# Four edits in the last two layers of an eight-layer kernel: lagged double norm, mixing projected ahead, leaner sorted routing, layer scale folded into weights

### What is the reference?

```python
x = x + ternary_ffn(layernorm(x))
x = x + L3_attn(layernorm(x))              # in it:
    normed = layernorm(x, ln1_g, ln1_b)
    r = normed @ Wr + br;  alpha = sigmoid(r[..., 0:1])
    halt = sigmoid(r[..., 1:2] + step_bias[step])          # three steps
    xs, z = split(normed @ Win_ssm)
    ssm = silu(conv4(xs)) * sigmoid(z) @ Wout_ssm
    attn = attention(normed) @ Wout * sigmoid(normed @ Wgate)   # 16 heads of 8, sequences of 256
    blended = ls1 * ((1 - alpha) * ssm + alpha * attn)
    moe = sum of 2 of 8 experts, weights topp / (sum(topp) + 1e-8), on layernorm(x + blended)
    out = weighted sum over the steps of (x + blended + ls2 * moe)  + x
x = x + L3_ffn(layernorm(x))               # router, 2 of 8 experts, softmax over the two weights
```

### What was edited?

- The two norms are made beside the ternary layer by `TwiceNorm`: the second norm's variance is worked out on POOL from the first's (v/(v+eps)); its stages lag one and two blocks behind the layer's matmuls.
- `phase_mix_inputs` projects two blocks ahead with doubled buffers; the gate's, the router's and the output's scalings move to ACT, the add of `ssm` to POOL; the router's weights get five columns, the fifth for 1 - alpha; `ls1` is multiplied once into `wssm` and into the attention's output weight, and the halting weights are made once at the end.
- `Dispatch`: the running count is added by a fifth matmul instead of DVE, the row names are written by POOL in the attention, and the softmax weights are made once for all tiles inside the sorted loops instead of for each block.
- The blend of the attention loses the add of `ssm` and the multiplication by `ls1`.

```diff
+class TwiceNorm(Norm):
+
+
+    lag = (1, 1, 2)
+
+    def __init__(self, k, bank, scale, shift, once):
+        super().__init__(k, 4, bank, scale=scale, shift=shift)
+        self.once = once
+        self.mv2, self.vare2, self.rstd2, self.twice, self.var2 = k.carve((2, 4, 2), (2, 4), (2, 4), (2, 4), (4,),
+                                                                          base=k.scr[:, 4000:4100])
+
+    def stats(self, dve, it):
+        k, mv = self.k, self.mv2[:, it % 2, :, :]
+        for j in range(4):
+            dve.bn_stats(k.stats[:, j, :], self.rows(it, j))
+        dve.drain()
+        for j in range(4):
+            dve.bn_aggr(mv[:, j, :], k.stats[:, j, :])
+        dve.drain()
+        dve.tensor_scalar_add(self.vare2[:, it % 2, :], mv[:, :, 1], LN_EPS).then_inc(self.e["var_ready"].sem, 1)
+
+    def pool_rstd(self, pool, it):
+
+        pool.wait_ge(self.e["var_ready"].sem, self.e["var_ready"].at(it))
+        half, rstd = self.k.neghalf[:, 0:4], self.rstd2[:, it % 2, :]
+        pool.tensor_tensor(rstd, self.vare2[:, it % 2, :], half, ALU.pow)
+        pool.drain()
+        pool.tensor_tensor(self.var2, self.mv2[:, it % 2, :, 1], rstd, ALU.mult)
+        pool.drain()
+        pool.tensor_tensor(self.var2, self.var2, rstd, ALU.mult)
+        pool.drain()
+        pool.tensor_scalar(self.var2, self.var2, LN_EPS, None, ALU.add)
+        pool.drain()
+        pool.tensor_tensor(self.var2, self.var2, half, ALU.pow)
+        pool.drain()
+        pool.tensor_tensor(self.twice[:, it % 2, :], self.var2, rstd, ALU.mult).then_inc(self.e["rstd_ready"].sem, 1)
+
+    def normalise(self, dve, it):
+        k, h = self.k, it % 2
+        dve.wait_ge(self.e["rstd_ready"].sem, self.e["rstd_ready"].at(it))
+        if it:
+            dve.wait_ge(self.e["turned"].sem, self.e["turned"].at(it - 1))
+        for j in range(4):
+            ins = dve.tensor_scalar(k.xn[:, j, :], self.rows(it, j), self.mv2[:, h, j, 0:1], self.twice[:, h, j:j + 1],
+                                    ALU.subtract, ALU.mult)
+        ins.then_inc(self.e["xn_ready"].sem, 1)
+        for j in range(4):
+            dve.tensor_scalar(self.once[:, it * 4 + j, :], self.rows(it, j), self.mv2[:, h, j, 0:1],
+                              self.rstd2[:, h, j:j + 1], ALU.subtract, ALU.mult)
+        dve.drain()
+        xb = k.X[:, 4 * it:4 * it + 4, :]
+        dve.tensor_tensor(xb, xb, self.once[:, 4 * it:4 * it + 4, :], ALU.add)
+        dve.drain()
+
+
+def staged_by(lag, order, eng, n, body, late):
+
+    for it in range(n + max(lag)):
+        def stages(it=it):
+            for s in order:
+                if 0 <= it - lag[s] < n:
+                    late(it - lag[s], s)
+        if it < n:
+            body(it, stages)
+        else:
+            stages()
...
+        if lag:
+
+            staged_by((2,), (0,), pe, NBLK, lambda it, stages: body(it, lambda s: stages() if s == 0 else None), late)
+        else:
+            over_staged(pe, NBLK, body, late, 2)
 
...
+        if lag:
+            staged_by(lag, (2, 0, 1), dve, NBLK, lambda it, stages: stages(), late)
+        else:
+            over_staged(dve, NBLK, body, late, 3)
...
 
-                sort.send(pool, b // 2 - 2, b % 2)
+                sort.name(pool, b // 2 - 2, b % 2)
+                sort.send(pool, b // 2 - 2, b % 2, range(2))
             if has(b + 1):
                 combined(b + 1, 0)
+            if sort and b >= 4:
+                sort.send(pool, b // 2 - 2, b % 2, range(2, 4))
...
-            if s == 5 and routed(b) is not None:
-                sort.exps(act, routed(b))
...
-            if s == 6 and sort and b >= 4 and b % 2 == 0:
-                sort.name_second(dve, b // 2 - 2)
             if s == 7 and routed(b) is not None:
                 sort.places(dve, routed(b), count)
-                sort.weigh(dve, routed(b))
             if s == 1 and has(b + 2):
                 low(b + 2)
...
+    e = k.signals(NBLK, xz_ready=1, nat_in=1, z_gate=1, g_gate=1, r_biased=1, r_kept=1, conv_ready=1, conv_gate=1, ssm_in=1,
+                  ssm_out=1, ssm_read=1)
+    c, sg, zg, u, share, wr, br, hl = k.carve((2, 512), (512,), (2, 512), (2, 512), (32, 5), (5,), (5,), (3, 32))
+    router_set = k.sem("router_set")
+    wo = attention_buffers(k)[3]
...
+        def project(it):
+            wait(pe, "conv_ready", it - 1)
+            pe.matmul(ps[:, 0, :], w["win"][:, 0:P], k.XT[:, cols(it)], start=True, stop=True)
+            wait(pe, "z_gate", it - 1)
+            pe.matmul(ps[:, 1, :], w["win"][:, P:2 * P], k.XT[:, cols(it)], start=True,
+                      stop=True).then_inc(e["xz_ready"].sem, 1)
+
+        def natural(it):
+            wait(pe, "g_gate", it - 1)
+            wait(pe, "r_biased", it - 1)
+            for j in range(4):
+                x = k.XT[:, BLK * it + j * P:BLK * it + j * P + P]
+                pe.matmul(ps[:, 2, j * P:(j + 1) * P], x, w["wgate"], start=True, stop=True)
+                ins = pe.matmul(ps[:, 3, 5 * j:5 * j + 5], x, wr, start=True, stop=True)
+            ins.then_inc(e["nat_in"].sem, 1)
+
+        def mix(it):
+            wait(pe, "ssm_in", it)
+            wait(pe, "ssm_read", it - 1)
+            for j in range(4):
+                ins = pe.matmul(ps[:, 4, j * P:(j + 1) * P], u[:, it % 2, j * P:(j + 1) * P], w["wssm"], start=True, stop=True)
+            ins.then_inc(e["ssm_out"].sem, 1)
+
+        for it in range(-2, NBLK):
+            if there(it + 2):
+                project(it + 2)
+                natural(it + 2)
+            if there(it):
+                mix(it)
+
+    def act(act):
+        def gates(it):
+            wait(act, "xz_ready", it)
+            wait(act, "ssm_in", it - 2)
+            act.activation(zg[:, it % 2, :], ps[:, 1, :], ACT.Sigmoid).then_inc(e["z_gate"].sem, 1)
+            wait(act, "nat_in", it)
+            act.activation(gate[:, tl(it), :], tiles4(ps[:, 2, :]), ACT.Sigmoid).then_inc(e["g_gate"].sem, 1)
+            wait(act, "r_biased", it)
+            act.activation(share[:, tl(it), :], share[:, tl(it), :], ACT.Sigmoid).then_inc(e["r_kept"].sem, 1)
+
+        def conv_gate(it):
+            wait(act, "conv_ready", it)
+            wait(act, "ssm_in", it - 1)
+            act.activation(sg, c[:, it % 2, :], ACT.Sigmoid).then_inc(e["conv_gate"].sem, 1)
+
+        def share_of(it):
+            wait(act, "g_gate", it)
+            wait(act, "r_kept", it)
+            for t in range(4 * it, 4 * it + 4):
+                act.activation(gate[:, t, :], gate[:, t, :], ACT.Copy, scale=share[:, t, 0:1])
+
+        def keep(it):
+            wait(act, "ssm_out", it)
+            for j in range(4):
+                t = 4 * it + j
+                ins = act.activation(ssm[:, t, :], ps[:, 4, j * P:(j + 1) * P], ACT.Identity, scale=share[:, t, 4:5])
+            ins.then_inc(e["ssm_read"].sem, 1)
+
+        for it in range(-1, NBLK):
+            if there(it + 1):
+                gates(it + 1)
+            if there(it + 1):
+                conv_gate(it + 1)
+            if there(it):
+                share_of(it)
+                keep(it)
...
+        for it in range(NBLK):
+            wait(pool, "ssm_read", it)
+            pool.tensor_tensor(xp[:, tl(it), :], xp[:, tl(it), :], ssm[:, tl(it), :], ALU.add)
...
+        dve.tensor_copy(wr[:, 0:1], w["wr"][:, 0:1])
+        dve.tensor_copy(wr[:, 1:4], w["wr"][:, 1:2].broadcast_to([P, 3]))
+        dve.tensor_scalar(wr[:, 4:5], w["wr"][:, 0:1], -1.0, None, ALU.mult)
+        dve.tensor_copy(br[:, 0:1], w["br"][:, 0:1])
+        dve.tensor_tensor(br[:, 1:4], w["br"][:, 1:2].broadcast_to([P, 3]), w["sb"], ALU.add)
+        dve.tensor_scalar(br[:, 4:5], w["br"][:, 0:1], -1.0, None, ALU.mult)
+        dve.tensor_tensor(w["wssm"], w["wssm"], w["ls1"], ALU.mult)
+        dve.tensor_tensor(wo, wo, w["ls1"], ALU.mult)
+        dve.drain().then_inc(router_set, 1)
+
+        def conv(it):
+            wait(dve, "xz_ready", it)
+            wait(dve, "ssm_in", it - 2)
+            dve.drain()
+            conv_taps(dve, two(c[:, it % 2, :]), two(ps[:, 0, :]), w["cw"], w["cb"])
             dve.drain().then_inc(e["conv_ready"].sem, 1)
 
...
+        def biased(it):
+            wait(dve, "nat_in", it)
+            dve.tensor_tensor(share[:, tl(it), :], ps[:, 3, 0:20].rearrange("p (j n) -> p j n", n=5), row4(br, 4),
+                              ALU.add).then_inc(e["r_biased"].sem, 1)
+
+        def gated(it):
+            wait(dve, "conv_gate", it)
+            dve.tensor_tensor(c[:, it % 2, :], c[:, it % 2, :], sg, ALU.mult)
             dve.drain()
...
+            wait(dve, "z_gate", it)
+            wait(dve, "ssm_out", it - 2)
+            dve.tensor_tensor(u[:, it % 2, :], c[:, it % 2, :], zg[:, it % 2, :], ALU.mult).then_inc(e["ssm_in"].sem, 1)
+
+        for it in range(-1, NBLK):
+            if there(it + 1):
+                conv(it + 1)
+                biased(it + 1)
+            if there(it):
+                gated(it)
```

(211 more changed lines are left out.)

102 lines of the change are left out of this document (29 added, 73 removed).

### What did one profiled run look like?

The page is one execution under the profiler, slowest core; times in us unless marked ns, Lnnn a source line. Parts: engine busy times, 40 slices in busy tenths (PEclk is TensorE's granted clock), DMA queues, the critical chain, the costliest instruction groups (busy, mean ns, idle before and its releaser), DMA issues. The chain is left out here.

```text
span 2197.4 us, 47845 instructions
## 1 busy us (share of the span) xinstructions
PE 1606.6 (73%) x16593; PEld 1148.6 (52%) x16593; DVE 1226.3 (56%) x3424; ACT 835.3 (38%) x1562; POOL 524.6 (24%) x718
## 2 busy tenths in 40 slices
PE   2877899998089889699978336688888389422892
PEld 1644566665034446488865224455555289322892
DVE  4655577775724447355542567578887344554334
ACT  1422355555021115344423111265655178200671
POOL 3101011111000003423200120013332346256451
PEclk9988799999589999799979657599998689655896
DMA  3000222220089990000001000122221133211234
GB/s 158 1 2 0 68 56 56 57 59 21 0 135 181 180 137 1 1 4 3 4 2 57 2 0 0 49 61 70 75 63 50 51 104 85 70 63 39 69 84 137
DMA packets 146575, 123.83 MB, mean 56 GB/s; under 512 B 16864, under 2 KB 135520, under 8 KB 145600
## 3 DMA queue, kind: packets, MB, share of 16 engines
q1 hardware_dynamic: 137728, 103.30, 21.8%
q0 software_dynamic: 8640, 17.78, 2.5%
HBM read 32.73 MB, written 54.60 MB: 40 GB/s over the span
## 5 line engine op out<-in xcount | busy, mean ns | idle before, releaser
L1312 DVE TENSOR_REDUCE small<-ps 128x8 f32<-128x1024 f32 (+1 forms) x256 | 310.7, 1223 | 111.9 <-PE ps L1082 73.2
L1226 ACT ACTIVATE scr<-ps 128x1024 f32<-128x1024 f32 x256 | 262.3, 1024 | 219.0 <-PE ps L1057 121.4
L239 POOL TENSOR_TENSOR rstd<-vare,neghalf 128x4 f32<-128x4 f32 (+1 forms) x88 | 79.3, 901 | 683.6 <-DVE vare L218 683.5
L1095 PE MATMUL ps<-scr 128*32 128x256 f32 x2048 | 171.3, 408 | 0.2 <-ACT scr L1226 0.2
L2559 POOL DMA_INDIRECT results<-scr x142 | 136.0, 957 | 123.2 <-DVE scr L2550 61.9
L2489 PE MATMUL ps<-scr 128*128 128x128 f32 x1136 | 155.0, 281 | 2.1 <-ACT scr L2516 2.1
L1044 PEld LDWEIGHTS ps<-scr_r 32*128 32x128 f32 x1024 | 81.9, 194 | 142.7 <-issue 75.4
L1044 PE MATMUL ps<-scr_r 32*128 32x256 f32 x1024 | 135.5, 343 | 24.6 <-ACT scr L1226 8.2
L1075 PE MATMUL ps<-scr_r 32*128 32x256 f32 x1024 | 138.4, 352 | 20.4 <-DMA scr_r<-scr_r 17.0
L2541 DVE TENSOR_TENSOR scr<-ps,scr 128x256 f32<-128x256 f32 x142 | 60.3, 425 | 155.3 <-ACT scr L2531 154.5
L2489 PEld LDWEIGHTS ps<-scr 128*128 128x128 f32 x1136 | 143.0, 198 | 2.7 <-issue 2.7
(11 more groups left out here) (391 smaller groups left out, 3639.0 us busy)
## 6 DMA issues: line engine op xcount, KB each, us to landing
scr_r<-scr_r SPq DMA_DIRECT2D x512, 64.0 KB
rows_m<-logits SPq DMA_DIRECT2D x8, 2064.0 KB, 30.7
rows_f<-logits SPq DMA_DIRECT2D x8, 2064.0 KB, 30.6
scr<-results SPq DMA_DIRECT2D x32, 256.0 KB
scr<-rows_m SPq DMA_DIRECT2D x71, 64.5 KB
scr<-rows_f SPq DMA_DIRECT2D x71, 64.5 KB
region<-in_l3f SPq DMA_DIRECT2D x1, 3076.0 KB, 9.9
scr<-in_l3m SPq DMA_DIRECT2D x1, 3072.0 KB, 9.5
```

What stands on the lines that cost most here:

```text
L239: pool.tensor_tensor(k.rstd[:, 0:self.J], k.vare[:, 0:self.J], k.neghalf[:, 0:self.J], ALU.pow).then_inc(self.e["rstd_ready"].sem, 1)
L1095: ins = pe.matmul(ps[32 * r:32 * r + 32, 6, col:col + 256], Vp[:, c % 2, 4 * kt + r, at:at + 32], PT[:, g % 2, r, kt * 256:kt * 256 + 256] ...
L1226: act.activation(PT[:, g % 2, 2 * x:2 * x + 2, :], ps[:, 4:6, :], ACT.Exp).then_inc(e["prob_ready"].sem, 1)
L1312: dve.tensor_reduce(nf[:, half, 0:blocks, at:at + 2].rearrange("p q a -> p a q"), ps[:, 2 * (p % 2):2 * (p % 2) + 2, :].rearrange("p a (q ...
```

### How long did it take before?

| | |
|---|---|
| time, median of 3 | 2192.46 us (2190.95 to 2192.5) |
| the profiled execution, its own time | 2199.26 us |
| its span in the profile | 2197.4 us |
| mean granted TensorE clock | 0.842 of full speed |
| PE, DVE, ACT, POOL busy | 1606.6, 1226.3, 835.3, 524.6 us |
| double norm phase | 1226 to 1294 us of the span |
| mixing phase | 1294 to 1387 us |
| last attention | 1387 to 1735 us |
| sorted loop, between, sorted loop | 1756 to 1882, to 2042, to 2197 us |

### Did it help?

Run time went down by 5.0%.

| | before | after |
|---|---|---|
| median of the timed runs | 2191.7 us (8 runs) | 2083.81 us (8 runs, 2078.84 to 2087.36) |
| ratio, 95% interval | | 0.9503 [0.9489, 0.9517] |
| span of the profiled execution | 2197.4 us | 2099.1 us |
| mean granted TensorE clock | 0.842 | 0.859 |
| PE, DVE, ACT, POOL busy | 1606.6, 1226.3, 835.3, 524.6 us | 1603.2, 1160.7, 852.2, 539.3 us |

The kernel is 107.9 us faster. PE does the same work (3.4 us less); what went is time in which it waited. The profiled execution of after took 2100.94 us, more than any timed run, 17.1 more than their median; the profiled execution of before took 7.6 us more than its median. So the two profiles understate the gain by some 10 us; where, the experiments show.

A forecast was written before the change was run, and what follows sets the result against it. The prediction took the touched stretches as bound by hand-overs, with no engine full. Its terms, -55, -32, -17, -15 and +5, summed to -114 us: 2078 us, between 2055 and 2108; faster 0.97, same 0.01, slower 0.02.

The forecast's parts named there:

- the double norm: Phase of two norms behind the ternary layer: its 68 us go, some work comes back in the ternary layer, net -55 us.
- the mixing: Mixing stage: projecting ahead makes it 60 us with fill and drain instead of 93, -32 us.
- the attention: Attention: two blend steps and some routing leave the chain; with PE near its own limit, counted as -17 us.
- between the sorted loops: Stage between the two sorted layers: without the weights in its loop a block loses about 2.5 us, counted as -15 us.
- +5 in them: Sorted loops: the exponentials move in, with two table loads of 1.28 us for each switch, +5 us.
- what comes back into the ternary layer: Ternary layer: four more transposes for each block, about 0.6 us times 8 on a busy PE.
- a wait on DVE and POOL: Slower case: the lagged norm makes the ternary layer wait, doubling its 7.5 us blocks; all slower conditions together give about 2205 us.
- what came behind the last block: Double norm's tail behind the last ternary block, from add and statistics to transpose and copy: about 9 us, by estimate.
- The loop of projection and convolution: Mixing: two projections at 3.8 us and the convolution at about 3.3 us, about 7.2 us a block instead of 11.
- the sum of DVE steps: Attention: two blend steps, 0.5 us each with drain, in each of 16 sequences; some 0.7 us of routing in each second one.
- The wait of PE named with it: Between the sorted layers: PE waits 4.2 us a block behind eight POOL sends that start once the weights are made.
- The forecast's own 2.5 us: Between the sorted layers: a block loses about 2.5 us without the weights in that loop.

### Why was the prediction right, and which terms were off?

The forecast was 2078 us, from -55 for the double norm, -32 for the mixing, -17 for the attention, -15 between the sorted loops and +5 in them. The kernel took 2083.8 us. The time lies 6 us from the forecast, but in part by luck: the double norm gave 12 us too little, while the attention and the stretch between the sorted loops gave some 4 to 5 us each more than counted. Two mechanisms were missed, what sets the pace of the ternary loop and what the attention's old steps cost.

**Main cause.** The largest part is the phase that made two norms with PE nearly idle: it is gone, and with it 42.9 us of the profile. Put back alone, it made the kernel 46.4 us slower. The mixing is next with 30.3 us, then the stage between the sorted loops with 19.9.

**Double norm, -55 forecast, -43 measured.** The mis-sized term is what comes back into the ternary layer. It was costed as PE's transposes, 0.6 us a block, on a loop bound by PE at 7.5 us; a wait on DVE and POOL was named only as what would make the kernel slower. The loop became one of DVE and POOL: normalising a block directly behind its statistics leaves DVE waiting 3.71 us for POOL's two powers, and 6.2 us of DVE's own work follow, 9.95 us a block. That is 2.4 us more in each of seven blocks, 17 us where 4.8 were counted; what came behind the last block, some 8 us by the rest of the sum, was near the 9 forecast. With only the order of DVE's three stages changed, finish and statistics of the next block first, a block took 7.86 us and the kernel 2070.9 us, 12.9 less. The lag had been put in, but the order left POOL no time inside it. A busy share would not have shown this: DVE was busy 40 of 70 us and POOL 22.

**Mixing, -32 forecast, -30.3 measured.** Projecting ahead took a block from 11 us to 6.0 to 7.3. The size agrees because two misses cancel. The loop of projection and convolution was costed at 7.2 us, with the two projections at the 3.8 us they took at a granted clock of 0.50. In the new loop the clock rose (0.71 in the first 20 us, 0.98 from then to the last block), and they took 2.0 us. Against that, the last block and the drain behind it took 16.7 us, where 60 us in all left some 10. The later blocks took 6.1 us, of which DVE was busy 5.4. About 0.85 us of each of those came with the change: POOL's new add makes DVE's product beside it take 1.5 instead of 0.7 us. With that add gone and the old blend in its place the stage took 55.2 us instead of 61.6. The Trainium skill ("SBUF — State Buffer", section "Who interferes with whom") says that a DVE instruction with two inputs in SBUF contends with a GpSimd instruction that reads SBUF, over a pair of ports that only one of them holds at a time. The rows agree: with the mixing one block at a time again, DVE's product began while POOL's add ran and ended 0.55 us behind it, where 0.69 us is its length alone.

**Attention, -17 forecast, some -21 measured.** The profiles show 11.1 us, but the execution profiled after was 17.1 us over its median and the one before 7.6. What the other stretches leave of the 107.9 us is some 21 us, an estimate. So the size is near, by luck. The step that failed is the sum of DVE steps: two at 0.5 us in each sequence for the blend and 0.7 us in each second one for the routing, 2.7 us for two sequences, cut to 17 us in all because PE is near its limit, with nothing for the clock.

Two sequences took 37.3 to 38.9 us before and mostly 34.6 after. With the old blend alone they took 37.9, with the old routing alone 37.5: each keeps most of the loss. In the three kernels that have the old blend, the old routing or both, the granted clock fell once in every two sequences, and in the changed kernel only in two of six. There a period with a fall of the usual length took 36.7 us instead of 34.6. So 2.1 us of the difference is the clock, lost once whether one old part is there or both. The steps themselves cost 0.8 us for the routing, as forecast, and 1.2 for the blend, not 2.0.

The fall stands behind a wait of PE. Before, PE did 0.08 us of work in a slice of 2 us around DVE's finding of the places, with the old blend 0.41 us, with the old routing 1.00 us, and each time the clock then stood at 0.50 (1.2 GHz) for 3 to 7 us. In the changed kernel it did at least 1.25 us in every 2 us of a period without a fall; a period with one looks the same ahead of it, so these traces don't say what decides there. The Trainium skill ("TensorE: Matmul & The Clock Gate", section "HAM oscillation — how this bites in real kernels") describes this kind of swing for a loop that waits for data in each turn. Here the traces show it behind waits of 1.0 to 2.0 us, once in 38 us.

**Between the sorted loops, -15 forecast, -19.9 measured.** POOL's eight sends began only after the weights, as told: POOL's idle time ahead of them fell from 5.3 to 2.5 us. The wait of PE named with it, 4.2 us, was not that one: it is still 4.1 us after, while PE's wait ahead of the ranking fell from 6.6 to 3.0. A block went from 16.5 to 13.5 us where 14 was forecast. The forecast's own 2.5 us in each of eight blocks make 20 us, not the 15 it counted. With the old routing back the stage took 152.8 us.

**Sorted loops, +5 forecast, +6.9 measured.** Each of the three exponentials brings two table loads of 1.28 us on ACT, and the second loop no longer begins with one: five more in all, 6.4 us. With the old routing the two stretches were 12.1 us shorter in sum, but also 5.3 us shorter than before, with the same code in them. So single profiles differ by that much here, and how much is ACT's loads and how much the rest of the weights, no run separates.

**What stays open.** Why the granted clock stayed at 0.50 for 20.5 us near the end of the attention in four of the eight profiles, PE busy 18.7 to 20.4 us of it; what decides whether it falls behind a short wait; and whether the stage ahead has a part in either.

The parts undone alone cost 46.4, 37.5, 32.9 and 13.5 us, 130 in sum against a gain of 107.9: blend and routing both count the clock's fall, and the old mixing beside POOL's add is slower than it was before.

### What carries over to other kernels?

When a stage is hidden behind another loop, cost the loop that results, engine by engine and in its order of issue: a producer and a consumer on two engines need a whole stage of other work between them, and a lag of one block gives none if the consumer comes first in the next turn. Where PE is near its limit, look at the granted clock within one period and at PE's wait ahead of a fall; shortening that wait can be worth more than its own length, and several small cuts may pay in full only together. Price a matmul by rows at the clock that the new loop will have, and look at both profiled executions beside their medians before setting stretches against each other. Undo parts one at a time before adding up their worth.

### What did the runs show of the hardware?

- A DVE product of two SBUF operands (128x512, float32) took 0.68 us alone and 1.5 us beside a POOL add of 1.3 to 1.5 us.
- A PE wait that left 0.08, 0.41 or 1.00 us of work in a slice of 2 us (three kernels) was followed within 2 us by a granted clock of 0.50 for 3 to 7 us, in every period. In one kernel, the same work took 36.7 us with such a fall and 34.6 without.
- The same attention took 345 to 365 us in single executions. In the longest the granted clock was at 0.50 for 20.5 us near the end: 18 us held 140 matmuls there and 210 at 1.00 in another, with PE busy 17.9 and 16.0 us.
- An activation table load took 1.28 us on ACT, and the next activation began right behind it (load at 1686.13, activation at 1687.42, after).
